# Second norm: x + s * g added by accumulating DMAs instead of VectorE

**Profiler page.** How to read it: one execution, slowest core, us unless ns; L and a number is a source line. 1 busy time by engine, 2 the same in 40 slices (tenths; PEclk the granted TensorE clock), 3 DMA queues, 4 the chain that set the end, 5 groups by cost and what they waited for, 6 DMA issues and landing times.

```text
span 662.0 us, 18725 instructions
## 1 busy us (share of the span) xinstructions
PE 503.7 (76%) x5747; PEld 430.1 (65%) x5748; DVE 514.6 (78%) x1134; ACT 481.7 (73%) x1020; POOL 335.4 (51%) x353
## 2 busy tenths in 40 slices
PE   0568989999998999999002475899976999999900
PEld 0455767777777888898002464788875888889700
DVE  6899888999957767677399969888874777767638
ACT  4996878888887767777258976777773777777646
POOL 3600027777714767677200505777760576767710
PEclk9758999999999999999655676999998999999955
DMA  8999001333332434332530641323323234434267
GB/s 302 309 249 236 4 1 42 115 108 107 95 62 51 88 79 86 86 78 63 186 132 1 72 58 41 100 84 95 99 67 51 47 85 82 90 78 90 52 225 283
DMA packets 109951, 69.14 MB, mean 104 GB/s; under 512 B 79195, under 2 KB 93601, under 8 KB 109889
## 3 DMA queue, kind: packets, MB, share of 16 engines
q1 hardware_dynamic: 88544, 46.84, 27.5%
q0 software_dynamic: 19840, 21.07, 13.5%
q10 hardware_dynamic: 1504, 0.44, 0.3%
HBM read 30.93 MB, written 33.18 MB: 97 GB/s over the span
## 4 chain that ended last, share of the span: by engine, by line
PE 50%; DVE 21%; ACT 12%; issue 9%; POOL 4%; DMA 3%; ACTq 0%; DVEq 0%; POOLq 0%; SPq 0%
PE bank L1200 14%; PE bank L1199 14%; PE bank L1201 12%; POOL experts_y L439 4%; ACT tv L514 3%; PE bank L1317 3%; PE bank L1382 3%; DVE stats L787 2%; ACT pt L673 2%; PE bank L1368 2%; DVE xn L858 2%; DVE x_sb L777 1%; DVE w L775 1%; DVE w L1172 1%; DVE x_sb L1179 1%
## 5 line engine op out<-in xcount | busy, mean ns | idle before, releaser
L439 POOL DMA_INDIRECT experts_y<-prob,ids x156 | 170.6, 1094 | 104.0 <-DVE prob L1142 57.5
L673 ACT ACTIVATE pt<-bank,b 128x256 f32<-128x256 f32 x312 | 123.1, 475 | 60.0 <-PE bank L1201 44.9
L428 POOL DMA_INDIRECT sorted_rows<-xn,pos x128 | 127.1, 993 | 39.4 <-issue 38.4
L1199 PE MATMUL bank<-w,h 128*128 x624 | 121.1, 218 | 6.3 <-DVE h L1136 4.6
L1200 PE MATMUL bank<-w,h 128*128 x624 | 118.6, 218 | 0.1
L1201 PE MATMUL bank<-w,h 128*128 x624 | 118.6, 218 | 0.0
L1199 PE MATMUL bank<-xgt,w 128*128 128x256 f16 x312 | 85.9, 275 | 5.5 <-DVE h L1134 3.5
L1200 PE MATMUL bank<-xgt,w 128*128 128x256 f16 x312 | 85.8, 275 | 0.0
L1201 PE MATMUL bank<-xgt,w 128*128 128x256 f16 x312 | 85.8, 275 | 0.0
L1247 PE MATMUL bank<-ident,xn 128*128 128x128 f16 x256 | 27.5, 294 | 65.0 <-DVE xn L858 63.5
L1132 DVE CAST h<-pt 128x512 f16<-128x512 f32 x78 | 35.3, 452 | 49.1 <-ACT pt L673 49.0
(11 more groups left out here) (200 smaller groups left out, 1499.4 us busy)
## 6 DMA issues: line engine op xcount, KB each, us to landing
sorted_rows<-slots SPq DMA_DIRECT2D x2, 5031.0 KB, 37.9
w<-experts_y SPq DMA_DIRECT2D x16, 512.0 KB, 7.2
x_sb<-in_L_attn_x SPq DMA_DIRECT2D x8, 512.0 KB, 8.9
h<-in_L_ffn_w SPq DMA_DIRECT2D x16, 256.0 KB
h<-in_L_ffn_W SPq DMA_DIRECT2D x16, 256.0 KB, 3.1
out<-x_sb SPq DMA_DIRECT2D x16, 256.0 KB, 3.2
experts_y<-prob,ids POOLq DMA_INDIRECT x156, 2.7
w<-in_L_ffn_w POOLq DMA_DIRECT2D x16, 128.0 KB, 27.2
```

What stands on the lines that cost most here:

```text
L428: g.indirect_dma_start(rows_d[l][:, :], bass.IndirectOffsetOnAxis(pos[:, t:t + 1], 0), xn16[:, t, :], None).then_inc(L[l][f"scat{t % 4}"], 16)
L439: g.indirect_dma_start(y_d[l][:, :], bass.IndirectOffsetOnAxis(ids[:, r, t:t + 1], 0), y_sb[:, s % 4, t, :], None, bounds_check=NT * P - 1 ...
L673: a.activation(h32[:, g, c * TS:c * TS + TS], bank[:, 2 + 2 * (r % 2) + g, c * TS:c * TS + TS], ACT.Gelu if l == 0 else ACT.Relu, bias=b1[ ...
L1199: pe.matmul(out, left(0), right(0), start=start, stop=False)
```

**Starting point.**

- time before, median of 3: 663.13 us (663.12 to 670.18)
- the profiled execution's own time: 663.8 us
- its span: 662.0 us
- busy in the span: PE, VectorE, ScalarE, GpSimd: 503.7, 514.6, 481.7, 335.4 us
- VectorE busy from 340 to 360 us, and from 360 to 380 us: 19.18 us, 18.98 us
- ScalarE busy in the same two stretches: 17.83 us, 18.38 us
- TensorE busy in the same two stretches, granted clock: 3.59 us at 0.50, 7.59 us at 0.59

**Reference program.**

```python
x = L0_attn_x                                  # (16, 512, 128) float32
xn = _layernorm(x, axis=-1)
s = _L0_attn_ref(xn, ...)                      # softmax attention
g = _silu(_L0_ffn_ref(xn, ...))                # 8 experts
x = x + s * g                                  # the sum that the change moves
xn = _layernorm(x, axis=-1)                    # the second norm
s = _L1_attn_ref(xn, L1_attn_W_qkv)            # linear attention, 16 heads
g = _silu(_L1_ffn_ref(xn, ...))                # 8 experts, top 1
x = x + s * g
return x

def _layernorm(x, axis=-1, eps=1e-05):
    m = jnp.mean(x, axis=axis, keepdims=True)
    v = jnp.var(x, axis=axis, keepdims=True)
    return (x - m) / jnp.sqrt(v + eps)
```

**Modification.** VectorE keeps the product `y * s` (`product`), which it now does for units 0 to 3 ahead of the first statistics, and for units 2j + 4 and 2j + 5 at the end of `body(j)`. The sum is done by one DMA per unit on GpSimd's queue, 128 rows of 4 KB from y to x in SBUF with an accumulating add; statistics wait for its semaphore, one of four used in turn. GpSimd waits for all eight before it starts the weight loads of the second layer. VectorE normalises and casts unit 6 beside unit 7, and ScalarE units 0 to 5.

```diff
--- before.py
+++ after.py
@@ -197,7 +197,7 @@
 
         ONLY = [["r0", "t_mm", "t_hi", "t_lo", "v_mm", "v_hi", "v_lo", "score", "rmax", "expd", "rcp", "pt", "pt_hi",
                  "pt_lo", "pv", "att"],
-                ["silu", "times_att", "added", "under_top", "gate_e"]]
+                ["silu", "times_att", "added0", "added1", "added2", "added3", "under_top", "gate_e"]]
         L = [{n: sem(f"{n}_{l}") for n in NAMES + ONLY[l]} for l in range(2)]
         LIN = {n: sem(f"lin_{n}") for n in ["qk", "v", "sq", "v_one", "norm2", "r0", "newton", "qn", "exp", "sp", "kv", "qt",
                                             "kvs", "qts", "out", "rdn", "att"]}
@@ -446,7 +446,12 @@
             token_slots(0)
             scatter(0)
             experts(0)
-            pool.wait_ge(L[1]["added"], NU)
+            for u in range(NU):
+                pool.wait_ge(L[1]["times_att"], u + 1)
+                g.dma_start(unit(x_sb, u).rearrange("p k d -> p (k d)"), y_all[u].rearrange("p k d -> p (k d)"),
+                            accum_op=ALU.add).then_inc(L[1][f"added{u % 4}"], 16)
+            for i in range(4):
+                pool.wait_ge(L[1][f"added{i}"], 16 * NU // 4)
             weights_high(1, fw1, fw2)
             token_slots(1)
             scatter(1)
@@ -526,7 +531,7 @@
                 def body(j):
                     for p in range(2):
 
-                        if 2 * j + p < NU - 1:
+                        if 2 * j + p < NU - 1 - l:
                             normalised(2 * j + p, j, p)
                     if l == 0 and j == 0:
                         inv_std(j + 1)
@@ -768,20 +773,16 @@
             def norm_stage(l):
                 S = L[l]
 
-                def finished_x(u):
-
-                    y, x = y_all[u], unit(x_sb, u)
+                def product(u):
+
                     dve.wait_ge(S["silu"], u + 1)
-                    v.tensor_tensor(y, y, unit_att(0, u), ALU.mult).then_inc(S["times_att"], 1)
-                    dve.wait_ge(S["times_att"], u + 1)
-                    v.tensor_tensor(x, x, y, ALU.add).then_inc(S["added"], 1)
-                    dve.wait_ge(S["added"], u + 1)
+                    v.tensor_tensor(y_all[u], y_all[u], unit_att(0, u), ALU.mult).then_inc(S["times_att"], 1)
 
                 def statistics(u):
                     if l == 0:
                         dve.wait_ge(s_x[u], 16)
                     else:
-                        finished_x(u)
+                        dve.wait_ge(S[f"added{u % 4}"], 16 * (u // 4 + 1))
                     x = unit(x_sb, u)
                     for k in range(KU):
                         v.bn_stats(stats[:, u % 2, k, :], x[:, k, :]).then_inc(S["stats"], 1)
@@ -837,21 +838,22 @@
                     v.scalar_tensor_tensor(out=shift[:, j % 2, :], in0=nw_a[:], scalar=-0.5, in1=y,
                                            op0=ALU.mult, op1=ALU.mult).then_inc(S["rstd"], 1)
 
-                def normalised(u):
+                def normalised(u, p):
 
                     dve.wait_ge(S["rstd"], NJ)
                     dve.wait_ge(S["lo"], u - 1)
                     j = u // 2
                     for k in range(KU):
-                        n = KU + k
-                        ins = v.tensor_scalar(xnf[:, 1, k, :], unit(x_sb, u)[:, k, :], nw_y[:, j % 2, n:n + 1],
+                        n = p * KU + k
+                        ins = v.tensor_scalar(xnf[:, p, k, :], unit(x_sb, u)[:, k, :], nw_y[:, j % 2, n:n + 1],
                                               shift[:, j % 2, n:n + 1], ALU.mult, ALU.add)
                     link(ins)
 
                 def halves(u, p):
                     hl = unit_hl(u)
-                    if l == 0 or u == NU - 1:
-                        if u < NU - 1:
+                    on_act = NU - 1 - l
+                    if l == 0 or u >= on_act:
+                        if u < on_act:
                             dve.wait_ge(S["xn"], KU * (u + 1))
                         v.tensor_copy(hl[:, :, 0, :], xnf[:, p, :, :]).then_inc(S["hi"], 1)
                     dve.wait_ge(S["hi"], u + 1)
@@ -865,8 +867,10 @@
                         if l == 1:
                             rstd_from_bits(j + 1)
                     if j == NJ - 1:
-                        normalised(NU - 1)
+                        normalised(2 * j + 1 - l, 1 - l)
                     halves(2 * j, 0)
+                    if l == 1 and j == NJ - 1:
+                        normalised(2 * j + 1, 1)
                     if l == 0 and within(j + 1, NJ):
                         rstd(j + 1)
                     halves(2 * j + 1, 1)
@@ -876,6 +880,9 @@
                         v_low(0, 0)
                     if l == 0 and j == 0:
                         small_weights()
+                    if l == 1 and within(j + 2, NJ):
+                        for p in range(2):
+                            product(2 * j + 4 + p)
                     if l == 0 and j == 1:
                         small_weights_of_later_stages()
                     if within(j - 2, NJ):
@@ -885,6 +892,9 @@
                 def keep_logits(u, p):
                     logits_of(l, u, p)
 
+                if l == 1:
+                    for u in range(4):
+                        product(u)
                 for u in range(2):
                     statistics(u)
                 variance(0)
```

**Predicted.** The prediction took VectorE to bound the second normalisation. Its terms, 4 (start) + 13 (later waits) + 3 (unit 6) - 9.8 (work off VectorE) - 2 (ScalarE), gave about 8 us more: 671 us, range 663 to 679.

**After the run.** The edit cost 1.8% of the run time.

The changed kernel takes 677.13 us (median of 4, 673.62 to 678.68), the kernel before 665.58 us beside it: a ratio of 1.0176, 95% interval 1.0135 to 1.0218. It is slower by 11 to 12 us at the medians. The profiled execution of the changed kernel has a span of 671.8 us.

A forecast was written before the change was run, and what follows sets the result against it.

The forecast's parts named there:

- The start: Ahead of the first shift: first statistics wait for accumulating DMAs with nothing to hide them; first shift some 4 us later.
- The waits of units 4 to 7: Later turns: statistics directly follow their products, so units 4-5 and 6-7 each expose about 6.5 us of DMA, 13 us.
- Work taken off VectorE: Behind the first shift: six sums of 1.23 us and two products of 1.22 us leave VectorE, 9.8 us less.
- Unit 6 on VectorE: End of the stage: normalising and casting unit 6 adds about 3 us; freed ScalarE gives back some 2 us at the tail.
- The rival that was named: DMA waits: transfers land 2.5 to 3 us after issue, waits about 1.5 us, about 658 us; faster by over 1%: 0.07.

**Why the prediction was right in its direction and short in its size.**

**The main cause.** The stage meant here runs from ScalarE's first silu of y to its last copy of transposed halves; the first shift is the value with which the normalising begins, and a unit is one of the eight 512 KB parts of x. The kernel is slower, above all, because the first statistics wait for accumulating DMAs that share the DMA engines with the loads of y. From the first silu to the first shift it takes 21.2 us instead of 12.2, which is 9.0 of the 11.4 us by which the stage grew. The waits for the DMAs in the later turns, 9.4 us, are as large, and they use up the 9.8 us of work that the change takes off VectorE there. With the loads of y for units 4 to 7, and what follows them, held until the first two sums had landed, it took 14.8 us, and the kernel 1.0068 of the one before instead of 1.0176. With plain copies in place of the accumulating DMAs, which leave out the sum and take half the DMA engines' time, it took 16.9 us, and the kernel the same time as before within its interval (1.0008). With units 0 to 3 summed on VectorE again, and so no DMA at the start, it took 12.2 us, and the stage was 6.3 us longer than before instead of 11.4.

**The direction and the range.** Slower by over 1% was forecast with a chance of 0.57, at 671 us and 663 to 679 us; measured were 677.13 us and a ratio of 1.0176. The sum was about 8 us, the measured difference 11 to 12. The mechanism was as forecast, statistics that wait for DMAs with nothing to hide them, but that the sum came this near is in part luck: three terms were too small by 5.0, 1.0 and 1.2 us (the start, unit 6, and a wait for ScalarE), and one, the later waits, was too large by 3.6 us.

**The start, forecast about 4 us: this term was mis-sized.** The forecast priced one accumulating DMA at 6 us and the second of a pair at 2 to 3 us more. Undisturbed that is a fair price: the pairs behind the start show 4.5 us and 6.0 us, and the two ends lie 2.6 us apart. But at the start, beside the loads of y, the statistics of units 0 and 1 began 10 and 12.7 us after the issue of their DMAs. The forecast even said that the loads of y still fill the DMA engines at that moment, and then took nothing for it. The kernel before had the rows for an estimate: its DMA engines are full from about 323 to 337 us, and the first product is ready at 327.6 us. Measured from the first silu, the first statistics came 9.2 us later and not 4.7, the second 9.0 and not 4. With the loads held back these transfers took 4.7 and 6.3 us.

**The waits of units 4 to 7, forecast 13 us, measured 9.4 us.** They were where they were said to be, at the opening of two turns, 3.74 + 0.97 + 3.73 + 1.00 us. The forecast took a pair's full time, about 6.5 us, where 4.7 us were exposed; in fact the first landed after 4.5 us and not 6, part of it behind the second product, and the second ran on behind the first unit's statistics.

**Work taken off VectorE, forecast 9.8 us.** Six sums of 1.23 us and two products of 1.22 us did leave the part behind the first shift. Where only units 0 to 3 were summed by DMA and VectorE kept the sums of units 4 to 7, that part was 1.8 us shorter than before: two sums and two products, 4.9 us, had left it, unit 6 on VectorE had added 2.0 us, and a wait for the DMA of unit 3 1.2 us. But a turn that no longer holds VectorE comes sooner to ScalarE's work: VectorE waited 1.2 us for ScalarE's half of unit 1, a wait that the forecast didn't have.

**Unit 6 on VectorE, forecast 3 us of work and 2 us given back, so about 1 us; measured 2.0 us.** With this part of the change alone the stage grew by 2.0 us. Only a wait of VectorE for ScalarE, 0.9 us, went away. The tail behind VectorE's last low half is 4.7 us before and after (384.76 to 389.48 us, and 394.85 to 399.56 us): one set of transposes, a wait of TensorE and ScalarE's last copy, which a free ScalarE doesn't shorten.

**The sum again with the measured terms:** 9.0 + 9.4 + 2.0 + 1.2 - 9.8 = 11.8 us, against 11.4 us in the trace; 0.4 us are not accounted for.

**The rival that was named.** Transfers that land 2.5 to 3 us after issue were to bring the time to 658 us. The plain copies come near to that case: behind the start they landed after 2.8 us at best and left waits of 2.63 and 2.03 us. The time was then 666.68 us beside 665.16: no gain even there. Behind the first shift it won 2.3 us, but the start still took 16.9 us instead of 12.2, where the 658 us leave next to nothing for the start.

**What to carry to other kernels.**

An operation that is moved from a busy engine to a DMA is bought with the latency of that DMA at each place where nothing else stands between issue and use. Look first at what the DMA engines do at the moment of the first issue: where loads keep them full, the price is not that of a lone transfer but that of a share, here 10 to 12.7 us instead of 4.5 to 6. Of two queues that meet, hold back the one whose data are wanted last; here that gave back 6.4 of 9.0 us, each figure from one trace. No kernel measured here with sums done by DMA was faster than the one before; the least slow took 1.0062 of its time.

**What the hardware showed that was not expected.**

- An accumulating DMA from SBUF to SBUF takes twice the DMA engines' time of a plain copy of the same rows: 2.10 MB in 640 packets took 35.2% of 30 us against 17.5%. Two of 512 KB each in a queue end 2.6 us apart, about 200 GB/s, where the loads of y alone run at about 395 GB/s.
- The sum of the traffic falls with it: with both kinds in flight the full engines moved about 250 GB/s, with accumulating DMAs alone 193 GB/s.
- GpSimd is busy longer for issuing one, 0.83 to 0.96 us against 0.53 to 0.58 us for the plain copy.
- With the same instructions up to that point, the first stretch of the stage took 21.2 us in the execution traced of the changed kernel and 19.0 us in that of the kernel with units 4 to 7 summed on VectorE. One trace of a contended stretch gives its size to about 2 us only.
